# A recurrent mixing stage on one core: its low-rank products side by side on TensorE

## The chip, the cores and the metric

The kernel runs on one core of one Trainium2 chip. Its time is the device time of one execution in microseconds (us); three timed executions of the kernel before gave 1431.78, 1437.53 and 1438.78, median 1437.53. All times below are in us unless they say ns. The engines are PE (TensorE matmul; PEld is its weight load), DVE (VectorE), ACT (ScalarE), POOL (GpSimd) and SP (SyncE, which issues transfers).

## The reference

Four layers follow one another on x of 16 sequences, 512 tokens, 128 channels, all in float32: an RWKV-6 mixing layer, a small routed feed-forward layer, a minimal GRU and a mixture of experts, each followed by a residual and a layer norm. Only the first matters here. Cut to its first half:

```
dxa    = shift(x) - x
xm     = x + dxa * miu_x
lora_h = tanh(xm @ A_lora).reshape(b, t, 5, 32)          # A_lora: 128 x 160
miu    = lambda_ + einsum('btfi,fic->fbtc', lora_h, B_lora)   # five products over 32
w_in, k_in, v_in, r_in, g_in = x + dxa * miu
k, v, r = k_in @ Wk.T, v_in @ Wv.T, r_in @ Wr.T
g      = silu(g_in @ Wg.T)
w      = td_miu + tanh(w_in @ td_A) @ td_B                # 128 -> 64 -> 128
decay  = exp(-exp(w))
# then, per head of 64 channels, the scan S = diag(decay) S + k^T v, y = r (S + u k^T v)
```

## The kernel before, in words

Activations lie channel by token: 128 partitions, 512 tokens of one sequence. The network is a software pipeline of four stages, `mix` (everything in the box above), `wkv` (the scan, done in blocks of 64 tokens by seven levels of masked products), `ffn` (router and feed-forward) and `gru` (GRU, the experts' router and the scatter of its rows). In turn i, stage `mix` works on sequence i, `wkv` on i-1, `ffn` on i-2 and `gru` on i-3; there are 19 turns, 16 of them with a mix stage. A turn has 17 steps. Every engine walks through the steps in the same way, and in a step through the live stages in a fixed order, mix, wkv, ffn, gru; PE alone takes gru, mix, ffn, wkv in steps 0 to 6. That order is the whole schedule: engines are in order and wait for semaphores. After the turns come the experts and the last layer norm, which the change does not touch.

What the prediction speaks of, with the lines of the profile:

- `mix` on PE. Step 2 multiplies x_mixed with the first 128 columns of A_lora (L677) and with the last 32 (L678); ACT takes tanh of both. Steps 3 to 7 hold one 32-row product each for the five mixes f0 to f4 (L690), into the PSUM banks mix0 and mix1 in turn; DVE adds lambda and multiplies with dx (L1062), POOL adds x (L1289). Step 8 is the decay's first product (L694), step 9 its second (L697) and the key product (L699), step 11 the receptance product (L703), step 13 values, step 16 the gate.
- `wkv`. In steps 0 to 6 PE makes a level's 16 small products (L732), DVE copies them under a mask (L1102) and scales total, receptance and key for the next level (L1090 to L1092). Step 7 has the last half level (L742), steps 8 to 10 the state products (L765) and the state on DVE (L1121, then L771 on PE), step 11 the group norm's first product (L776).
- `ffn` and `gru` share DVE and POOL: POOL's power operations (L1283) for the router and the norms, POOL's eight scatters per sequence (L1330), DVE's router sums (L1160 to L1166), DVE's x of the third norm (L1237), PE's broadcast of a norm's factor (L659).

A float32 product is two instructions on PE in the trace, so x2 is one product.

Of the kernel before, what the change touches and what calls it, by code (L numbers as in the profile page):

```python
# [17 lines left out]
F32 = mybir.dt.float32  # L18
# [41 lines left out]
def build_network(nc, x_t, params, masks, experts, out):  # L60
    with ExitStack() as ctx:
# [135 lines left out]
        class Top2:  # L197


            def __init__(self, tag):  # L200
# [15 lines left out]
        bank = {n: ctx.enter_context(nc.psum_tensor(n, [P, T], F32))  # L216
                for n in ("mix0", "mix1", "ffn0", "ffn1", "gru0", "gru1")}
# [4 lines left out]
        mix0, mix1 = bank["mix0"], bank["mix1"]  # L222
        ffn0, ffn1, gru0, gru1 = bank["ffn0"], bank["ffn1"], bank["gru0"], bank["gru1"]

        sem = sems(
            "passed params_in masks_in zeroed_slots zeroed_parts cleared alpha_tanh setup_dve setup_pe setup_done"

# [381 lines left out]
        def _(sp):  # L609
            sp.dma_start(par[:, :], params).then_inc(sem["params_in"], 16)  # L610
            sp.dma_start(mask[:, :, :], masks).then_inc(sem["masks_in"], 16)
            empty_slots = slots_in.rearrange("(n p r) c -> n p r c", p=P, r=16)
# [31 lines left out]
        def _(pe):  # L644
# [27 lines left out]
            def mix(step, j):  # L672
                if step == 2:
                    pe.wait_ge(sem["gate_ready"], j)
                    pe.wait_ge(sem["value_ready"], 3 * j)
                    pe.wait_ge(sem["x_mixed_ready"], j + 1)
                    mm(mix0[:, :], p("lora_a", 0, P), x_mixed[:, :], start=True, stop=True)  # L677
                    mm(mix1[0:RANK, :], p("lora_a", P), x_mixed[:, :], start=True, stop=True).then_inc(sem["lora_ps"], 1)  # L678
                if 3 <= step <= 7:
                    f = step - 3  # L680
                    ps = (mix0, mix1)[f % 2]
# [4 lines left out]
                    if f < 4:  # L686
                        lhs, rhs = p("lora_b")[f * RANK:(f + 1) * RANK], lora[f * RANK:(f + 1) * RANK, :]
                    else:
                        lhs, rhs = p("lora_b4", parts=RANK), lora4[:, :]
                    mm(ps[:, :], lhs, rhs, start=True, stop=True).then_inc(sem["miu_ps"], 1)  # L690
# [9 lines left out]
                if step == 11:  # L700
                    pe.wait_ge(sem["exp_w_ready"], j + 1)
                    pe.wait_ge(sem["mixed_ready"], MIXES * j + 4)
                    mm(mix0[:, :], p("wr"), mixed[:, 3, :], start=True, stop=True).then_inc(sem["r_ps"], 1)  # L703
# [173 lines left out]
        def _(act):  # L877
# [7 lines left out]
            def mix(step, j):  # L885
                if step == 2:
                    act.wait_ge(sem["lora_ps"], j + 1)
                    f(lora[:, :], mix0[:, :], ACT.Tanh).then_inc(sem["lora_ready"], 1)
                    f(lora4[:, :], mix1[0:RANK, :], ACT.Tanh).then_inc(sem["lora_ready"], 1)
                if step == 8:  # L890
                    act.wait_ge(sem["td_ps"], j + 1)
                    f(td_hid[:, :], mix0[0:TD, :], ACT.Tanh).then_inc(sem["td_ready"], 1)
# [538 lines left out]
```

## Time and profile before

| | |
|---|---|
| timed executions, median of 3 (lowest, highest) | 1437.53 (1431.78, 1438.78) |
| profiled execution, first to last instruction | 1432.9 |
| what lies around that span | not in the profile; the median is 4.6 above it |
| busy: PE, DVE, POOL, ACT | 1114.7 (78%), 881.7 (62%), 621.2 (43%), 534.9 (37%) |
| the five 32-row products (L690), 160 records | 118.7 busy, 847 ns each |
| mean granted clock of TensorE | 0.839 of full speed |

The page gives busy time, span and groups; the timeline gives single instructions with the idle time before them and who ended it. A full turn takes some 65 us. A busy PE is not a PE that sets the pace: which engine waits for which, stretch by stretch of a turn, is read from the timeline. The granted clock has two levels in this trace, 1.0 and 0.5 of 2.4 GHz.

### The profile page before, as it was taken

The page shows a single profiled execution, that of the slowest core. Times are in us where ns is not written, and L with a number is a line of the kernel's source. Part 1 is how long each engine was busy: PE and PEld are TensorE (multiplying, and loading weights), DVE is VectorE, ACT ScalarE, POOL GpSimd, SP SyncE. Part 2 cuts the span into 40 slices and gives each one's busy share as a digit, 9 for nine tenths or more (in the row PEclk, how much of TensorE's full clock was granted, in tenths as well). Part 3 has the DMA queues.
Part 4 walks back from the last instruction along what each step waited for, and adds up shares of the span by engine and source line. Part 5 has one row for each costly group of instructions (what it writes and reads, how often), then busy time and mean ns, then how long its engine had stood idle before and what let it go on. Part 6 is the DMA issues. An engine that isn't in the chain of part 4 may idle for free. (4 is left out here: it accounts for less than half of the span.)

```text
span 1432.9 us, 24608 instructions
## 1 busy us (share of the span) xinstructions
PE 1114.7 (78%) x8462; PEld 687.6 (48%) x8462; DVE 881.7 (62%) x2549; ACT 534.9 (37%) x971; POOL 621.2 (43%) x500
## 2 busy tenths in 40 slices
PE   5878888888878788878888888887756299999900
PEld 1444454445545354444445454544532278888700
DVE  3446757566665758576666658575534267777645
ACT  1223232323333232423233232423221178888715
POOL 1223416254352616253353616153341326666666
PEclk8787897979898898989898888979775599999955
DMA  9900000101000000000010100001000023333156
GB/s 187 165 23 9 28 27 22 32 13 37 7 37 8 36 29 22 29 15 37 7 37 7 37 29 22 26 11 48 3 9 3 24 60 97 86 108 100 56 185 183
DMA packets 48461, 68.15 MB, mean 48 GB/s; under 512 B 6390, under 2 KB 31296, under 8 KB 48288
## 3 DMA queue, kind: packets, MB, share of 16 engines
q1 hardware_dynamic: 31776, 48.40, 13.9%
q0 software_dynamic: 8192, 14.97, 3.2%
q10 hardware_dynamic: 8448, 4.20, 1.0%
q8 instruction: 25, 0.41, 0.1%
q14 instruction: 20, 0.16, 0.0%
HBM read 31.49 MB, written 38.01 MB: 49 GB/s over the span
## 5 line engine op out<-in xcount | busy, mean ns | idle before, releaser
L1330 POOL DMA_INDIRECT slots_in<-x_rows,slot_scatter x128 | 130.8, 1022 | 142.6 <-DVE x_rows L1270 100.1
L489 POOL DMA_INDIRECT parts<-tile_out,tile_dest x128 | 137.3, 1073 | 97.1 <-issue 66.2
L1283 POOL TENSOR_TENSOR gn_rstd<-gn_var,powers 128x8 f32<-128x8 f32 x16 | 26.5, 1656 | 269.4 <-DVE gn_var L1129 269.4
L1289 POOL TENSOR_TENSOR mixed<-mixed,x_in 128x512 f32<-128x512 f32 x80 | 89.3, 1121 | 104.5 <-DVE mixed L1062 104.2
L690 PE MATMUL mix<-lora,par 32*128 32x512 f32 x160 | 118.7, 847 | 12.9 <-ACT lora L879 11.8
L443 DVE TENSOR_TENSOR act_low<-act_h,act_high 128x512 fp32r<-128x512 f32 x128 | 85.4, 688 | 56.0 <-ACT act_high L393 56.0
L1283 POOL TENSOR_TENSOR ln_rstd<-ln_var,powers 128x4 f32<-128x4 f32 x48 | 48.7, 1015 | 151.8 <-DVE ln_var L1140 104.8
L732 PEld LDWEIGHTS wkv_banks<-recep,key 64*64 64x64 f32 x3072 | 63.1, 153 | 86.4 <-issue 85.1
L1102 DVE COPY_PREDICATED att<-mask,wkv_banks 128x512 f32<-128x512 uint32 x112 | 81.0, 724 | 38.1 <-PE wkv_banks L732 33.8
L1283 POOL TENSOR_TENSOR rc<-rc_sq,powers 128x32 f32<-128x32 f32 x16 | 87.7, 5480 | 23.9 <-DVE rc_sq L1156 23.7
L1062 DVE SCALAR_TENSOR_TENSOR mixed<-mix,par,dx 128x512 f32<-128x512 f32 x80 | 59.3, 743 | 45.6 <-PE mix L690 45.6
L732 PE MATMUL wkv_banks<-recep,key 64*64 64x64 f32 x3072 | 76.9, 246 | 8.6 <-DVE key L1092 5.3
L393 ACT CAST act_high<-act_h 128x512 fp32r<-128x512 f32 x128 | 76.0, 622 | 0.0
L879 ACT ACTIVATE att_off<-wkv_banks 64x512 f32<-64x512 f32 x16 | 9.4, 590 | 144.6 <-PE wkv_banks L742 144.6
L879 ACT ACTIVATE tanh_h<-ffn,small 128x512 f32<-128x512 f32 x32 | 22.0, 687 | 97.7 <-PE ffn L812 97.7
L879 ACT ACTIVATE wkv_sq<-wkv_banks 128x512 f32<-128x512 f32 x32 | 19.1, 597 | 95.0 <-PE wkv_banks L789 55.5
L1092 DVE TENSOR_TENSOR key<-key,total 128x256 f32<-128x256 f32 x96 | 53.8, 561 | 0.0
L412 ACT ACTIVATE act_h<-wkv_banks,expert_par 128x512 f32<-128x512 f32 x64 | 43.1, 688 | 28.3 <-PE wkv_banks L375 28.3
L345 PE MATMUL gru<-act_high,w_high 128*128 128x512 f32 x128 | 53.0, 414 | 0.0
L659 PE MATMUL gru<-par,ln_rstd 128*128 128x128 f32 x128 | 23.0, 335 | 36.9 <-POOL ln_rstd L1283 36.9
L347 PE MATMUL gru<-act_high,w_low 128*128 128x512 f32 x128 | 50.3, 393 | 0.0
L346 PE MATMUL gru<-act_low,w_high 128*128 128x512 f32 x128 | 50.0, 391 | 0.0
(286 smaller groups left out, 2913.0 us busy)
## 6 DMA issues: line engine op xcount, KB each, us to landing
slots_in<-empty_slot SPq DMA_DIRECT2D x8, 1040.0 KB, 22.9
tile_in<-slots_in SPq DMA_DIRECT2D x32, 260.0 KB, 2.6
parts<-no_output SPq DMA_DIRECT2D x16, 512.0 KB, 3.7
part_in<-parts SPq DMA_DIRECT2D x16, 512.0 KB, 4.7
expert_par<-experts SPq DMA_DIRECT2D x8, 514.5 KB, 4.4
x_in<-x_t SPq DMA_DIRECT2D x16, 256.0 KB, 2.7
x_res<-x_t SPq DMA_DIRECT2D x16, 256.0 KB, 2.9
out_dram<-y_out ACTq DMA_DIRECT2D x16, 256.0 KB, 2.6
```

The costliest lines, as they stand in the source:

```text
L345: mm(down_bank[:, :], w2_of(w_high, s, k), act_high[:, b, k, :], start=(k == 0), stop=False)
L393: nc.scalar.copy(act_high[:, b, m, :], act_h[:, b, m, :]).then_inc(sem["act_high_ready"], 1)
L443: v.tensor_tensor(act_low[:, b, m, :], act_h[:, b, m, :], act_high[:, b, m, :], ALU.subtract).then_inc(sem["act_split_ready"], 1)
L489: nc.gpsimd.indirect_dma_start(parts, bass.IndirectOffsetOnAxis(ap=tile_dest[:, u, r:r + 1], axis=0), tile_out[:, b, r, :], None, bounds_c ...
L690: mm(ps[:, :], lhs, rhs, start=True, stop=True).then_inc(sem["miu_ps"], 1)
L732: last = mm(by_head[q * 64:q * 64 + 64, h, c, :], key[h * 64:h * 64 + 64, tok], right[h * 64:h * 64 + 64, tok], start=True, stop=True)
L1062: stt(mixed[:, f, :], (mix0, mix1)[f % 2][:, :], p("lam", f, f + 1), dx[:, :], ALU.add, ALU.mult).then_inc(sem["mixed_part"], 1)
L1092: tt(k, k, right, ALU.mult).then_inc(sem["level_scaled"], 1)
L1102: v.copy_predicated(att[:, :, :, :], mask[:, step, :].unsqueeze(1).unsqueeze(1).to_broadcast([P, HEADS, SUB, 64]), by_head).then_inc(sem[" ...
L1283: return g.tensor_tensor(out, in_, powers[:, which, 0:n], ALU.pow)
L1289: g.tensor_tensor(mixed[:, f, :], mixed[:, f, :], x_in[:, 1:T + 1], ALU.add).then_inc(sem["mixed_ready"], 1)
L1330: g.indirect_dma_start(slots_in, bass.IndirectOffsetOnAxis(ap=slot_scatter[:, 2 * c + n:2 * c + n + 1], axis=0), x3_rows[:, n, c, :], None ...
```

## The change

Five edits in the mix stage, all for one sequence at a time:

- the last 32 columns of A_lora are multiplied in four blocks of 128 tokens; block c goes to partitions 32c to 32c+31 of one bank, and ACT takes tanh of the four blocks one by one;
- f0 and f1 stand next to each other in step 3, f2 and f3 in step 5; f4 stays in step 7. Each pair lies on different rows of the array and goes to different banks;
- the decay's first product is made in two halves of 256 tokens, to partitions 0 to 63 and 64 to 127 of one bank, so that ACT's tanh covers 128 partitions and 256 columns;
- its second product is made in two halves that read partitions 0 to 63 and 64 to 127 and write different banks; td_b therefore lies twice in SBUF, brought by two more transfers at the start. ACT's exp reads the first halves of both banks;
- since mix1 now holds half of the decay, the key product waits for the exp and moves from step 9 to step 11, ahead of the receptance product.

On PE, in the middle of a turn (steps 3 to 7), the order before; `mix<-lora` are f0 to f4, `wkv_banks` the level products, `gru` and `ffn` the other stages:

```order
L690 MATMUL mix<-lora,par 128x512
L812 MATMUL ffn<-val,par 128x512
L732 MATMUL wkv_banks<-recep,key 64x64 x16
L849 MATMUL gru<-x,par 128x512
L850 MATMUL gru<-hidden,folded 128x512
L690 MATMUL mix<-lora,par 128x512
L732 MATMUL wkv_banks<-recep,key 64x64 x16
L650 MATMUL gru<-par,gru_sq 128x1 x4
L690 MATMUL mix<-lora,par 128x512
L812 MATMUL ffn<-val,par 128x512
L732 MATMUL wkv_banks<-recep,key 64x64 x16
L659 MATMUL gru<-par,ln_rstd 128x128 x4
```

Before, the fourth product (f3) and the next level product follow the last row shown. The same stretch after the change:

```order
L697 MATMUL mix_banks<-lora,par 128x512 x2
L828 MATMUL ffn<-val,par 128x512
L748 MATMUL wkv_banks<-recep,key 64x64 x16
L865 MATMUL gru<-x,par 128x512
L866 MATMUL gru<-hidden,folded 128x512
L748 MATMUL wkv_banks<-recep,key 64x64 x16
L657 MATMUL gru<-par,gru_sq 128x1 x4
L697 MATMUL mix_banks<-lora,par 128x512 x2
L828 MATMUL ffn<-val,par 128x512
L748 MATMUL wkv_banks<-recep,key 64x64 x16
L666 MATMUL gru<-par,ln_rstd 128x128 x4
L748 MATMUL wkv_banks<-recep,key 64x64 x16
```

f1 has moved up past four groups of products of other stages, f3 past three; behind the broadcast (L659 before, L666 after) the level product now follows at once.

On PE in steps 9 to 11, before: the decay's second product, the key product, the state products, the router's, the receptance product and the group norm's:

```order
L697 MATMUL mix<-td_hid,par 128x512
L699 MATMUL mix<-mixed,par 128x512
L765 MATMUL wkv_banks<-value,key_rows 128x128 x3
L816 MATMUL ffn<-par,expert_w 24x128 x4
L771 MATMUL wkv_banks<-recep,state 128x128 x3
L822 MATMUL ffn<-expert_wt,exact 128x512 x2
L703 MATMUL mix<-mixed,par 128x512
L776 MATMUL wkv_banks<-y_sb,par 128x512
```

And after:

```order
L712 MATMUL mix_banks<-td_hid,td_b 128x256 x2
L781 MATMUL wkv_banks<-value,key_rows 128x128 x3
L832 MATMUL ffn<-par,expert_w 24x128 x4
L787 MATMUL wkv_banks<-recep,state 128x128 x3
L838 MATMUL ffn<-expert_wt,exact 128x512 x2
L717 MATMUL mix_banks<-mixed,par 128x512
L719 MATMUL mix_banks<-mixed,par 128x512
L792 MATMUL wkv_banks<-y_sb,par 128x512
```

The key product (L699 before, L717 after) has moved behind four groups of products; the decay's second is two products of 256 columns. The diff, cut to its core:

```diff
+        td_b = sb("td_b", [P, P])
...
-        td_hid = sb("td_hid", [TD, T])
+        td_hid = sb("td_hid", [P, T // 2])
...
+        mix_banks = ctx.enter_context(nc.psum_tensor("mix_banks", [P, 2 * T], F32))
+        mix0, mix1 = mix_banks[:, 0:T], mix_banks[:, T:2 * T]
+        w_halves = mix_banks[:, :].rearrange("p (b t) -> p b t", b=2)[:, :, 0:T // 2]
...
+            for n in range(2):
+                sp.dma_start(td_b[n * TD:(n + 1) * TD, :], params[0:TD, td_from:td_from + P]).then_inc(sem["td_b_in"], 16)
...
-                    mm(mix1[0:RANK, :], p("lora_a", P), x_mixed[:, :], start=True, stop=True).then_inc(sem["lora_ps"], 1)
-                if 3 <= step <= 7:
-                    f = step - 3
...
-                    if f == 0:
-                        pe.wait_ge(sem["lora_ready"], 2 * j + 2)
-                    if f >= 2:
-                        pe.wait_ge(sem["mixed_part"], MIXES * j + f - 1)
...
+                    for c in range(SUB):
+                        last = mm(mix1[c * RANK:(c + 1) * RANK, 0:P], p("lora_a", P), x_mixed[:, c * P:(c + 1) * P], start=True, stop=True)
+                    last.then_inc(sem["lora_ps"], 1)
+                if step in (3, 5):
+                    first = step - 3
+                    if first == 0:
+                        pe.wait_ge(sem["lora_ready"], 5 * j + 5)
                     else:
+                        pe.wait_ge(sem["mixed_part"], MIXES * j + 2)
+                    for f, ps in ((first, mix0), (first + 1, mix1)):
+                        rows = slice(f * RANK, (f + 1) * RANK)
+                        mm(ps[:, :], p("lora_b")[rows], lora[rows, :], start=True, stop=True).then_inc(sem["miu_ps"], 1)
+                if step == 7:
+                    pe.wait_ge(sem["mixed_part"], MIXES * j + 3)
+                    mm(mix0[:, :], p("lora_b4", parts=RANK), lora4[:, :], start=True, stop=True).then_inc(sem["miu_ps"], 1)
...
-                    mm(mix0[0:TD, :], p("td_a"), mixed[:, 0, :], start=True, stop=True).then_inc(sem["td_ps"], 1)
+                    for n in range(2):
+                        last = mm(mix0[n * TD:(n + 1) * TD, 0:T // 2], p("td_a"), mixed[:, 0, n * T // 2:(n + 1) * T // 2], start=True, stop=True)
+                    last.then_inc(sem["td_ps"], 1)
                 if step == 9:
                     pe.wait_ge(sem["td_ready"], j + 1)
-                    mm(mix0[:, :], p("td_b", parts=TD), td_hid[:, :], start=True, stop=True).then_inc(sem["w_ps"], 1)
+                    pe.wait_ge(sem["td_b_in"], 32)
+                    for n, ps in enumerate((mix0, mix1)):
+                        half = slice(n * TD, (n + 1) * TD)
+                        last = mm(ps[:, 0:T // 2], td_b[half, :], td_hid[half, :], start=True, stop=True)
+                    last.then_inc(sem["w_ps"], 1)
+                if step == 11:
+                    pe.wait_ge(sem["exp_w_ready"], j + 1)
                     pe.wait_ge(sem["mixed_ready"], MIXES * j + 2)
                     mm(mix1[:, :], p("wk"), mixed[:, 1, :], start=True, stop=True).then_inc(sem["k_ps"], 1)
...
-                    f(lora4[:, :], mix1[0:RANK, :], ACT.Tanh).then_inc(sem["lora_ready"], 1)
+                    for c in range(SUB):
+                        f(lora4[:, c * P:(c + 1) * P], mix1[c * RANK:(c + 1) * RANK, 0:P], ACT.Tanh).then_inc(sem["lora_ready"], 1)
...
-                    f(exp_w[:, :], mix0[:, :], ACT.Exp, bias=p("td_miu")).then_inc(sem["exp_w_ready"], 1)
+                    f(exp_w[:, :].rearrange("p (b t) -> p b t", b=2), w_halves, ACT.Exp, bias=p("td_miu")).then_inc(sem["exp_w_ready"], 1)
```

## Rows read from the trace of the kernel before

**Rows 1.** The page's head and PE's line: busy us, share, instructions.

```profile
span 1432.9 us, 24608 instructions
...
PE 1114.7 (78%) x8462; PEld 687.6 (48%) x8462; DVE 881.7 (62%) x2549; ACT 534.9 (37%) x971; POOL 621.2 (43%) x500
```

**Rows 2.** Timeline, POOL, one turn: start, us, engine, line, operation, [idle before <- releaser].

```profile
603.01 1.05 POOL L1330 DMA_INDIRECT slots_in<-x_rows,slot_scatter  x1 [5.79 <-DVE x_rows L1270]
...
613.33 5.48 POOL L1283 TENSOR_TENSOR rc<-rc_sq,powers 128x32 f32<-128x32 f32 x1
...
625.39 2.13 POOL L1289 TENSOR_TENSOR mixed<-mixed,x_in 128x512 f32<-128x512 f32 x2
```

**Rows 3.** Timeline, DVE, the same turn, steps 4 to 6.

```profile
618.84 0.22 DVE L1160 TENSOR_REDUCE rc_sum<-rc 128x8 f32<-128x64 f32 x1 [0.92 <-POOL rc L1283]
...
623.83 0.42 DVE L1092 TENSOR_TENSOR key<-key,total 128x256 f32<-128x256 f32 x1
625.54 0.75 DVE L1062 SCALAR_TENSOR_TENSOR mixed<-mix,par,dx 128x512 f32<-128x512 f32 x1 [1.30 <-PE mix L690]
626.79 0.73 DVE L1102 COPY_PREDICATED att<-mask,wkv_banks 128x512 f32<-128x512 uint32 x1 [0.49 <-PE wkv_banks L732]
...
627.82 0.42 DVE L1092 TENSOR_TENSOR key<-key,total 128x256 f32<-128x256 f32 x1
```

**Rows 4.** Timeline, PE, the same turn, step 6.

```profile
622.62 1.13 PE L659 MATMUL gru<-par,ln_rstd 128*128 128x128 f32 x8 [2.68 <-POOL ln_rstd L1283]
...
625.44 1.13 PE L732 MATMUL wkv_banks<-recep,key 64*64 64x64 f32 x32
```

**Rows 5.** Timeline, PE, the same turn, steps 8 to 11.

```profile
636.50 1.06 PE L650 MATMUL gru<-par,x 128*128 128x8 f32 x8 [0.89 <-DVE x L1237]
...
637.98 1.12 PE L697 MATMUL mix<-td_hid,par 64*128 64x512 f32 x2
639.03 1.12 PE L699 MATMUL mix<-mixed,par 128*128 128x512 f32 x2
640.00 0.83 PE L765 MATMUL wkv_banks<-value,key_rows 128*128 128x128 f32 x6
...
642.63 0.94 PE L771 MATMUL wkv_banks<-recep,state 128*128 128x128 f32 x6 [1.37 <-DVE state L1121]
...
644.15 1.82 PE L703 MATMUL mix<-mixed,par 128*128 128x512 f32 x2
...
647.48 0.79 PE L826 MATMUL ffn<-x,folded 128*128 128x512 f32 x1
```

**Rows 6.** Timeline, PE: the first turn, and a norm's broadcast into 64-partition halves.

```profile
21.42 1.13 PE L690 MATMUL mix<-lora,par 32*128 32x512 f32 x4 [1.22 <-ACT lora L879]
...
654.24 1.09 PE L659 MATMUL wkv_banks<-par,gn_rstd 128*64 128x128 f32 x16
```

**Rows 7.** Timeline, ACT: both tanh of the low-rank products, and a very short operation.

```profile
607.01 1.05 ACT L879 ACTIVATE lora<-mix 128x512 f32<-128x512 f32 x2
...
635.88 0.20 ACT L879 ACTIVATE ffn_ratio<-ffn_gap 128x4 f32<-128x4 f32 x1 [1.75 <-DVE ffn_gap L1180]
```

**Rows 8.** Timeline of the third turn, POOL's two adds and DVE beside them.

```profile
106.58 2.14 POOL L1289 TENSOR_TENSOR mixed<-mixed,x_in 128x512 f32<-128x512 f32 x2
...
106.91 0.85 DVE L1163 SCALAR_TENSOR_TENSOR rc_cen<-rc_sum,rc 128x64 f32<-128x64 f32 x1
107.79 1.01 DVE L1164 TENSOR_TENSOR rc_sq<-rc_cen 128x64 f32<-128x64 f32 x1
...
108.84 0.22 DVE L1165 TENSOR_REDUCE rc_sum<-rc_sq 128x8 f32<-128x64 f32 x1
```

**Rows 9.** Timeline of the second turn, in which only mix and wkv run.

```profile
46.09 1.54 PE L678 MATMUL mix<-x_mixed,par 128*32 128x512 f32 x2
...
48.46 0.72 DVE L1102 COPY_PREDICATED att<-mask,wkv_banks 128x512 f32<-128x512 uint32 x1 [2.41 <-PE wkv_banks L732]
```

**Rows 10.** Windows: stretch, length, PE, PEld, DVE, ACT, POOL busy, granted clock, DMA, GB/s.

```profile
644.50:647.70 3.20, 3.20 (x5) 1.23 (x4) 2.82 (x14) 0.00 (x0) 0.00 (x0) 0.50 0.00 0
```

More of the change, by code:

```diff
@@ L216, in build_network @@
         bank = {n: ctx.enter_context(nc.psum_tensor(n, [P, T], F32))
-                for n in ("mix0", "mix1", "ffn0", "ffn1", "gru0", "gru1")}
+                for n in ("ffn0", "ffn1", "gru0", "gru1")}
+        mix_banks = ctx.enter_context(nc.psum_tensor("mix_banks", [P, 2 * T], F32))
+        mix0, mix1 = mix_banks[:, 0:T], mix_banks[:, T:2 * T]
+        w_halves = mix_banks[:, :].rearrange("p (b t) -> p b t", b=2)[:, :, 0:T // 2]
         wkv_banks = ctx.enter_context(nc.psum_tensor("wkv_banks", [P, 2 * T], F32))
@@ L221, in build_network @@
         by_head = wkv_banks[:, :].rearrange("p (h n t) -> p h n t", h=HEADS, t=64)[:, :, 0:SUB, :]
-        mix0, mix1 = bank["mix0"], bank["mix1"]
         ffn0, ffn1, gru0, gru1 = bank["ffn0"], bank["ffn1"], bank["gru0"], bank["gru1"]
         sem = sems(
-            "passed params_in masks_in zeroed_slots zeroed_parts cleared alpha_tanh setup_dve setup_pe setup_done"
+            "passed td_b_in params_in masks_in zeroed_slots zeroed_parts cleared alpha_tanh setup_dve setup_pe setup_done"
             " x_in_loaded dx_ready x_mixed_ready lora_ps lora_ready miu_ps mixed_part mixed_ready"
@@ L610, in _ @@
             sp.dma_start(par[:, :], params).then_inc(sem["params_in"], 16)
+            td_from = col["td_b"][0]
+            for n in range(2):
+                sp.dma_start(td_b[n * TD:(n + 1) * TD, :], params[0:TD, td_from:td_from + P]).then_inc(sem["td_b_in"], 16)
             sp.dma_start(mask[:, :, :], masks).then_inc(sem["masks_in"], 16)
@@ L677, in mix @@
                     mm(mix0[:, :], p("lora_a", 0, P), x_mixed[:, :], start=True, stop=True)
-                    mm(mix1[0:RANK, :], p("lora_a", P), x_mixed[:, :], start=True, stop=True).then_inc(sem["lora_ps"], 1)
-                if 3 <= step <= 7:
-                    f = step - 3
-                    ps = (mix0, mix1)[f % 2]
-                    if f == 0:
-                        pe.wait_ge(sem["lora_ready"], 2 * j + 2)
-                    if f >= 2:
-                        pe.wait_ge(sem["mixed_part"], MIXES * j + f - 1)
-                    if f < 4:
-                        lhs, rhs = p("lora_b")[f * RANK:(f + 1) * RANK], lora[f * RANK:(f + 1) * RANK, :]
-                    else:
-                        lhs, rhs = p("lora_b4", parts=RANK), lora4[:, :]
-                    mm(ps[:, :], lhs, rhs, start=True, stop=True).then_inc(sem["miu_ps"], 1)
+                    for c in range(SUB):
[5 more added lines that the diff above has]
+                        pe.wait_ge(sem["lora_ready"], 5 * j + 5)
+                    else:
+                        pe.wait_ge(sem["mixed_part"], MIXES * j + 2)
[5 more added lines that the diff above has]
+                    mm(mix0[:, :], p("lora_b4", parts=RANK), lora4[:, :], start=True, stop=True).then_inc(sem["miu_ps"], 1)
                 if step == 8:
@@ L693, in mix @@
                     pe.wait_ge(sem["mixed_ready"], MIXES * j + 1)
-                    mm(mix0[0:TD, :], p("td_a"), mixed[:, 0, :], start=True, stop=True).then_inc(sem["td_ps"], 1)
+                    for n in range(2):
+                        last = mm(mix0[n * TD:(n + 1) * TD, 0:T // 2], p("td_a"), mixed[:, 0, n * T // 2:(n + 1) * T // 2], start=True, stop=True)
+                    last.then_inc(sem["td_ps"], 1)
                 if step == 9:
                     pe.wait_ge(sem["td_ready"], j + 1)
-                    mm(mix0[:, :], p("td_b", parts=TD), td_hid[:, :], start=True, stop=True).then_inc(sem["w_ps"], 1)
+                    pe.wait_ge(sem["td_b_in"], 32)
[5 more added lines that the diff above has]
+                    pe.wait_ge(sem["exp_w_ready"], j + 1)
                     pe.wait_ge(sem["mixed_ready"], MIXES * j + 2)
                     mm(mix1[:, :], p("wk"), mixed[:, 1, :], start=True, stop=True).then_inc(sem["k_ps"], 1)
-                if step == 11:
-                    pe.wait_ge(sem["exp_w_ready"], j + 1)
                     pe.wait_ge(sem["mixed_ready"], MIXES * j + 4)
@@ L888, in mix @@
                     f(lora[:, :], mix0[:, :], ACT.Tanh).then_inc(sem["lora_ready"], 1)
-                    f(lora4[:, :], mix1[0:RANK, :], ACT.Tanh).then_inc(sem["lora_ready"], 1)
+                    for c in range(SUB):
+                        f(lora4[:, c * P:(c + 1) * P], mix1[c * RANK:(c + 1) * RANK, 0:P], ACT.Tanh).then_inc(sem["lora_ready"], 1)
                 if step == 8:
                     act.wait_ge(sem["td_ps"], j + 1)
-                    f(td_hid[:, :], mix0[0:TD, :], ACT.Tanh).then_inc(sem["td_ready"], 1)
+                    f(td_hid[:, :], mix0[:, 0:T // 2], ACT.Tanh).then_inc(sem["td_ready"], 1)
                 if step == 10:
                     act.wait_ge(sem["w_ps"], j + 1)
-                    f(exp_w[:, :], mix0[:, :], ACT.Exp, bias=p("td_miu")).then_inc(sem["exp_w_ready"], 1)
+                    f(exp_w[:, :].rearrange("p (b t) -> p b t", b=2), w_halves, ACT.Exp, bias=p("td_miu")).then_inc(sem["exp_w_ready"], 1)
                     act.wait_ge(sem["exp_w_ready"], j + 1)
```

## The prediction

> **What bounds the kernel now.** I read the busy shares first, then the waits, then one turn of the pipeline (599 to 664 us) engine by engine in the timeline, and last the granted clock. PE is busy 78% of a span of 1432.9 us [rows 1], which looks like a PE bound. The timeline of the turn says otherwise: three engines take turns at setting the pace, and in two of the three stretches PE is not it.
>
> Stretch one ends at 618.84. POOL issues eight scatters from 603.01 and then runs one power operation until 613.33 + 5.48 = 618.81 [rows 2]; DVE reaches its router sums early and waits 0.92 for it [rows 3]. Nothing that PE does sooner before this point can shorten the turn, and 0.92 is spare.
>
> Stretch two, 618.84 to 636.50, is DVE's: its operations stand end to end, with two waits for PE in it: 1.30 for the fourth mix product and 0.49 for the level product queued behind that [rows 3]. It ends where PE waits 0.89 for DVE's x [rows 5].
>
> Stretch three, 636.50 to the next turn, is PE's, in program order, with short waits such as the 1.37 for DVE's state at 642.63 [rows 5].
>
> **The change part by part.** *Do neighbours overlap in full precision?* In the first turn, where nothing stood between them, two 32-row products (four passes) took 1.13 together [rows 6]; a single product of 512 columns takes 1.05 from its start to the next one's (637.98 to 639.03) [rows 5]. Column blocks: eight products of 128 columns into 64-partition halves took 1.09 [rows 6], where 1024 columns one after another would take 2.1. So I price a pair at 1.1, the four 128-column blocks at 0.3 to 0.5, and a pair of 256-column halves at 0.53. Bounds: half the time (0.53) and no gain (1.05).
>
> *The 32-column product* saves 0.55 to 0.75 of PE per turn, in stretch one. ACT gets four short tanh for one long. The two old ones took 1.05 together, one of four columns takes 0.20 [rows 7]; four lie between 0.8 and 2.1, I take 0.9, so the first mix product comes 0.3 to 0.4 later. Both are covered by POOL's 0.92. Cost and gain: 0. If ACT took the upper end, up to 0.7 of it could show.
>
> *The pair f0, f1* now lies wholly in step 3: PE has one product less in step 4, before 618.84. Gain 0, same cover.
>
> *The pair f2, f3* is where a stall goes. f3 now stands before POOL's ln_rstd (PE waits 2.68 for that at 622.62) and no longer between the broadcast and the last level product (step 6) [rows 4]. The level product can start when DVE's key scale ends, 623.83 + 0.42 = 624.25, instead of 625.44. DVE starts its masked copy 1.35 after the level product's start (626.79 - 625.44), so at 625.7, some 1.1 earlier than 626.79. What is late next? The three scales behind the copy read two SBUF operands each. POOL runs its adds for f2 and f3 back to back from 625.39 to 627.52 [rows 2]; before, they lay beside DVE's wait and its copy, now they lie beside the scales. The trace has this very meeting once: at 106.58 POOL runs two adds in 2.14, and DVE's two small two-operand operations beside them take 0.85 and 1.01, the first ending between the adds, the second just after the last, while a reduce with one operand takes 0.22 [rows 8]. So each side gets the port when the other's current instruction ends. Put here: copy until 626.33, first scale held to 626.45, second add until about 627.65, then two scales of 0.42 that follow at 0.34: 628.4. Before, the scales ended at 627.82 + 0.42 = 628.24 [rows 3]. I take a gain of 0 (ends: 0.2 lost, 1.2 gained). Everything up to 636.50 is DVE's, so the halved first decay product, which lies beside DVE's work there, gives nothing either.
>
> The Trainium skill, page "SBUF — State Buffer", section "SBUF: two separate sides", says that the port pair shared by GpSimd and VectorE is locked for the whole instruction by whoever starts first. It does not say who comes next; if VectorE, once in, kept the pair for all three scales, they would end near 627.2 and stretch two would give 1.0 a turn, which is rival B. The row at 107.79, held although 106.91 had just got in, speaks against it.
>
> *The second decay product in halves* is in stretch three, PE's own: 1.05 becomes 0.53, 0.52 gained.
>
> *The key product moves* from before the state products (639.03, 0.97 long) to behind the exp wait [rows 5]. The state products start 1.5 earlier (638.5 for 640.00), and so do DVE's state and the 1.37 hole; the 0.97 is paid again before the receptance product. No engine gets work in the hole, so the move is 0. The added wait is for ACT's exp; queued behind it on PE stand the key, receptance and group norm products. What covers it: the exp can run once the decay product is done, and PE then still has the state products, the hole and the router's spread ahead of that wait. If that cover went, the rest of the exp, at most one ACT operation, would show.
>
> *Setup*: two small transfers ahead of the masks on SP's queue; taken as 0, at most 1 once.
>
> *Sum.* Turns 2 to 15 (14 of the 16 with a mix stage) run the router chain: 14 x 0.52 = 7.3. Turn 0 ends on a transfer and gives 0. Turn 1 has no router yet: there DVE waits 2.41 for the level product behind a 32-column product of 1.54 [rows 9]; about 1.0 of it goes, and 0.5 in its last part: 1.5. Together 8.8: span 1424.1. The median of the timed runs, 1437.53, lies 4.6 above this span; kept, the time is 1428.7.
>
> **The rivals.**
> B, the port leaves DVE its lead: 1.0 more in 14 turns, 1428.7 - 14 = 1414.7. For it: DVE's three scales are issued without waits between. Against: rows 8.
>
> C, the clock (slower): PE's work shrinks, its holes do not. In 644.5 to 647.7 the granted clock is 0.50, the lower of its two levels (1.2 GHz), soon after the 1.37 wait; receptance and group norm products then take 3.33 (644.15 to 647.48) against 2 x 0.97 [rows 5, 10]. That is 1.4. If the thinner stretch 619 to 632 leaves the clock low past 636.50, or a second low stretch falls into PE's own part, a turn loses 1.4 and wins 0.52. It decides from 0.52 a turn on: 14 x 0.88 = 12.3 more, less turn 1's 1.5: 1448. Against it: a low stretch in DVE's part costs nothing. [...]
>
> D, no overlap, halves and pairs one after another: 1437.5, no change. Against: rows 6. A weaker form: passes of one product finish before the neighbour's start, three quarters of the time; then 0.26 a turn, 1432.
>
> E, the shifted work takes the low stretch out of PE's part: 1.4 more in 14 turns, 1409. For it: key, receptance and group norm products now stand dense behind each other.
>
> **How the numbers follow.** This forecast 0.48 (its own range 1422 to 1436 with the 3.5 either way that the runs scatter), B 0.12, C 0.18, D 0.09, E 0.13. The range reaches to E and C: 1408 to 1447. A change of 0.5% (7.2 us) is what can be told from none. Faster than 1430.3: two thirds of the forecast, all of B and E, 0.58. Slower than 1444.7: most of C, 0.15. The rest, 0.27, within.
>
> **What would show it.** Right: two adjacent 32-row products within 1.1 to 1.2; DVE's wait for POOL grown to about 2; no DVE wait for PE's fourth mix product, and in its place one scale of over 1.0 in step 6; decay halves within 0.55; state products 1.5 earlier after x, the group norm product 0.5 earlier; turns 0.5 shorter. Wrong: scales of 0.42 right after the copy (B), low clock in PE's own part in more or fewer places (C, E), pairs of 2.1 (D).

## The result, and the profile after

The kernel after is slower by 0.9%: median 1449.39 (1442.09 to 1468.12) against 1437.53 (1430.56 to 1440.37) of the kernel before on the same chip, a ratio of 1.009, interval 1.0054 to 1.0125. One of its seven executions, 1468.12, is a slow one (1.8% above the fastest) and is left out of the ratio. The forecast was 1428.7, range 1408 to 1447. The profiled execution took 1454.73. Its head, against [rows 1]: PE's busy time falls by 23.0, and still the span grows by 19.6.

```profile
span 1452.5 us, 24994 instructions
PE 1091.7 (75%) x8622; PEld 709.1 (49%) x8622; DVE 898.5 (62%) x2549; ACT 539.4 (37%) x1019; POOL 622.4 (43%) x500
```

The mean granted clock is 0.811, against 0.839 before. Turn by turn (start of POOL's power operation to the next one's) the kernel before takes 64.5 to 66.1 in twelve steady turns. After, from the fifth steady turn on, one and the same program takes two lengths in turn: 69.55, 63.6, 69.55, 63.6. To see where they part, I cut a turn at four places: the power operation's start, the decay's first product, the logits product after x (PE's own part begins here), the feed-forward's sum. Columns: the stretch, its length, busy time of each engine, the granted clock, DMA. The kernel before:

```profile
613.30:630.80 17.50, 13.64 (x141) 6.79 (x139) 13.20 (x35) 2.94 (x5) 12.60 (x8) 0.80 0.01 4
630.80:636.50 5.70, 4.81 (x53) 2.73 (x53) 5.32 (x17) 1.28 (x3) 3.35 (x3) 0.70 0.17 46
636.50:647.48 10.98, 9.61 (x39) 5.37 (x40) 6.16 (x29) 3.96 (x7) 0.00 (x0) 0.86 0.00 0
647.48:678.20 30.72, 25.01 (x234) 14.84 (x233) 18.12 (x52) 12.46 (x23) 11.80 (x11) 0.99 0.11 41
```

The kernel after, first a short turn, then a long one:

```profile
689.80:708.23 18.43, 11.51 (x148) 6.46 (x143) 15.69 (x35) 3.38 (x6) 12.91 (x9) 0.87 0.01 4
708.23:713.85 5.62, 4.68 (x56) 3.41 (x56) 5.24 (x16) 1.08 (x3) 3.30 (x3) 0.59 0.12 47
713.85:722.90 9.05, 7.69 (x41) 4.94 (x42) 5.62 (x26) 3.96 (x7) 0.00 (x0) 1.00 0.00 0
722.90:753.40 30.50, 25.06 (x241) 15.14 (x240) 18.65 (x55) 12.96 (x26) 11.78 (x11) 0.95 0.11 41
753.40:770.81 17.41, 11.57 (x140) 6.52 (x139) 14.03 (x35) 2.94 (x5) 12.93 (x9) 0.79 0.01 4
770.81:776.43 5.62, 5.02 (x55) 3.71 (x56) 5.24 (x16) 1.08 (x3) 3.30 (x3) 0.50 0.19 47
776.43:791.58 15.15, 14.20 (x40) 8.77 (x41) 7.62 (x37) 3.96 (x7) 0.00 (x0) 0.51 0.00 0
791.58:823.00 31.42, 26.96 (x240) 16.28 (x238) 16.44 (x42) 12.52 (x26) 11.83 (x12) 0.88 0.11 40
```

The third line of each four decides: 10.98 before at a clock of 0.86, 9.05 in the short turn at 1.00, 15.15 in the long one at 0.51. The second line shows where it starts: before, the clock comes back during it (0.70); in the long turn it stays at 0.50. The low stretch runs from 764.1 to 791.4, 27.3 long, against 10.2 (624.0 to 634.2) before. In the short turn it runs from 706.0 to 712.9. In all three the clock falls ahead of the decay's first product, by 6.7 in the long turn, 6.8 before and 2.2 in the short turn, so that product doesn't bring the fall. The long turn and the one before begin alike and differ in when the clock comes back.

The decay's first product in the kernel before, and what follows it:

```profile
630.80 1.97 PE L694 MATMUL mix<-mixed,par 128*64 128x512 f32 x2 [1.19 <-DVE mixed L1062]
632.70 0.90 PE L749 MATMUL wkv_banks<-par,key 128*128 128x128 f32 x3
```

The long turn of the kernel after on PE, from DVE's part into PE's own:

```profile
762.73 1.13 PE L666 MATMUL gru<-par,ln_rstd 128*128 128x128 f32 x8 [2.98 <-POOL ln_rstd L1300]
764.45 1.13 PE L748 MATMUL wkv_banks<-recep,key 64*64 64x64 f32 x32 [0.60 <-issue]
765.51 2.07 PE L700 MATMUL mix_banks<-lora,par 32*128 32x512 f32 x2
770.81 1.12 PE L705 MATMUL mix_banks<-mixed,par 128*64 128x256 f32 x4 [1.43 <-DVE mixed L1079]
772.46 0.88 PE L765 MATMUL wkv_banks<-par,key 128*128 128x128 f32 x3 [0.53 <-DVE key L1109]
776.43 1.88 PE L657 MATMUL gru<-par,x 128*128 128x8 f32 x8
779.18 1.23 PE L712 MATMUL mix_banks<-td_hid,td_b 64*128 64x256 f32 x4
783.79 1.65 PE L787 MATMUL wkv_banks<-recep,state 128*128 128x128 f32 x6 [0.95 <-DVE state L1138]
786.52 2.08 PE L717 MATMUL mix_banks<-mixed,par 128*128 128x512 f32 x2
788.38 1.92 PE L719 MATMUL mix_banks<-mixed,par 128*128 128x512 f32 x2
790.09 1.66 PE L792 MATMUL wkv_banks<-y_sb,par 128*128 128x512 f32 x2
```

And the same products of PE's own part in the short turn:

```profile
713.85 1.06 PE L657 MATMUL gru<-par,x 128*128 128x8 f32 x8 [0.41 <-DVE x L1254]
715.33 0.70 PE L712 MATMUL mix_banks<-td_hid,td_b 64*128 64x256 f32 x4
715.96 0.94 PE L781 MATMUL wkv_banks<-value,key_rows 128*128 128x128 f32 x6
718.69 0.94 PE L787 MATMUL wkv_banks<-recep,state 128*128 128x128 f32 x6 [1.36 <-DVE state L1138]
720.22 1.13 PE L717 MATMUL mix_banks<-mixed,par 128*128 128x512 f32 x2
721.18 1.02 PE L719 MATMUL mix_banks<-mixed,par 128*128 128x512 f32 x2
```

Row by row the long turn's products in PE's own part take 1.8 to 1.9 times as long and wait for nothing new; the one wait there (0.95) is shorter than the short turn's 1.36. No wait explains the 6.1 between 15.15 and 9.05; the clock does.

One wait is new ahead of PE's own part. Before, the whole first product (1.97) lasts until the products behind it can start. The halves take 1.12, and then PE waits 0.53 for DVE's key (772.46): part of what was taken from PE has become a gap. It stands in every steady turn of after, short or long.

### The profile page after: what moved, and what is told of

Read it like the earlier page. It is cut to its first block and busy times, and to the rows that moved or that the text cites. A ratio compares the mean times of both kernels' runs of the same rounds, so it can differ in the third digit from the quotient of the medians.

```text
span 1452.5 us, 24994 instructions
## 1 busy us (share of the span) xinstructions
PE 1091.7 (75%) x8622; PEld 709.1 (49%) x8622; DVE 898.5 (62%) x2549; ACT 539.4 (37%) x1019; POOL 622.4 (43%) x500
## 5 line engine op out<-in xcount | busy, mean ns | idle before, releaser
L748 PEld LDWEIGHTS wkv_banks<-recep,key 64*64 64x64 f32 x3072 | 66.4, 161 | 83.7 <-issue 82.5
L748 PE MATMUL wkv_banks<-recep,key 64*64 64x64 f32 x3072 | 80.0, 254 | 28.1 <-issue 15.3
L1079 DVE SCALAR_TENSOR_TENSOR mixed<-mix_banks,par,dx 128x512 f32<-128x512 f32 x80 | 59.0, 740 | 12.3 <-PE mix_banks L697 10.3
L1109 DVE TENSOR_TENSOR key<-key,total 128x256 f32<-128x256 f32 x96 | 64.1, 668 | 0.0
L697 PE MATMUL mix_banks<-lora,par 32*128 32x512 f32 x128 | 44.4, 776 | 21.9 <-ACT lora L895 20.4
L666 PE MATMUL gru<-par,ln_rstd 128*128 128x128 f32 x128 | 22.0, 326 | 42.3 <-POOL ln_rstd L1300 42.3
## 6 DMA issues: line engine op xcount, KB each, us to landing
slots_in<-empty_slot SPq DMA_DIRECT2D x8, 1040.0 KB, 20.5
```

The costliest lines, as they stand in the source:

```text
L748: last = mm(by_head[q * 64:q * 64 + 64, h, c, :], key[h * 64:h * 64 + 64, tok], right[h * 64:h * 64 + 64, tok], start=True, stop=True)
L1109: tt(k, k, right, ALU.mult).then_inc(sem["level_scaled"], 1)
```

## The experiments

Times are medians; ratios are to the kernel before, run on the same chip. The table gives means over twelve steady turns of each profiled execution, cut at the end of POOL's power operation and at the logits product; "low" is time at a granted clock of 0.50. "Past x" counts those of the twelve turns in which the low stretch of DVE's part lasts over 1 us beyond the logits product's start. "Gap" is PE's wait for DVE's key behind the decay's first product. The profiled executions of e1 (1449.9) and e12 (1428.6) lie 9 above and 6 below their medians.

| kernel | median | ratio (95%) | turn | to logits | PE's own part | low in it | past x | gap |
|---|---|---|---|---|---|---|---|---|
| before | 1437.5 | 1 | 65.00 | 18.13 | 46.87 | 4.65 | 0 | 0 |
| after | 1449.4 | 1.009 (1.0054 to 1.0125) | 66.17 | 18.02 | 48.14 | 12.85 | 6 | 0.53 |
| e3 low-rank half alone | 1435.2 | 0.9995 (0.9976 to 1.0014) | 64.82 | 17.84 | 46.98 | 8.41 | 0 | 0 |
| e4 decay half alone | 1478.6 | 1.029 (1.0266 to 1.0315) | 68.45 | 18.44 | 50.01 | 12.95 | 8 | 0.60 |
| e6 e3 + key late | 1439.7 | 1.0027 (1.0001 to 1.0054) | 65.05 | 18.26 | 46.78 | 9.48 | 0 | 0 |
| e5 after, key early | 1466.2 | 1.0202 (1.0159 to 1.0245) | 66.55 | 18.04 | 48.51 | 12.40 | 6 | 0.53 |
| e12 after, first halves twice | 1434.4 | 0.9982 (0.9962 to 1.0002) | 64.06 | 17.97 | 46.09 | 7.89 | 0 | 0 |
| e13 e4, first halves twice | 1439.4 | 1.0022 (0.9999 to 1.0046) | 65.19 | 18.80 | 46.39 | 4.72 | 0 | 0 |
| e14 e5, first halves twice | 1444.7 | 1.0044 (1.0021 to 1.0066) | 65.46 | 18.12 | 47.34 | 9.32 | 0 | 0 |
| e1 after, two products before the broadcast | 1440.5 | 0.9992 (0.9964 to 1.0021) | 66.21 | 17.96 | 48.26 | 13.11 | 5 | 0.53 |
| e8 after, extra product before the first halves | 1474.4 | none | 67.96 | 18.21 | 49.75 | 17.44 | 0 | 0.11 to 0.48 |
| e9 after, extra product after x | 1454.9 | 1.015 (1.0106 to 1.0193) | 66.55 | 18.25 | 48.29 | 11.12 | 6 | 0.53 |
| e2 before, two products before the broadcast | 1436.1 | 0.9987 (0.9967 to 1.0007) | 64.91 | 17.96 | 46.95 | 4.65 | 0 | 0 |
| e7 e3 + key in the wait for state | 1411.3 | 0.9835 (0.981 to 0.9861) | 63.14 | 18.00 | 45.14 | 6.54 | 0 | 0 |
| e10 before + key in the wait for state | 1416.5 | 0.9857 (0.9826 to 0.9888) | 63.81 | 18.74 | 45.07 | 2.81 | 0 | 0 |
| e11 e7 + two products before the broadcast | 1413.1 | 0.9828 (0.9799 to 0.9857) | 63.15 | 18.10 | 45.05 | 6.59 | 0 | 0 |

The part up to the logits product hardly moves (17.84 to 18.80); the differences arise in PE's own part. The last two columns go together: the low stretch lasts past x only in kernels with the gap, and in no kernel whose first product is whole or issued twice. e8 is apart, and is told below.

### Which half of the change

**e3**, the decay's products and the key product as before:

```diff
-  two halves of td_a, two halves of td_b, key product in step 11
+  mm(mix0[0:TD, :], p("td_a"), mixed[:, 0, :], ...)                        # step 8
+  mm(mix0[:, :], p("td_b", parts=TD), td_hid[:, :], ...); key product       # step 9
```

> Only the low-rank half of the change: column blocks and four tanh, pairs f0/f1 and f2/f3. The decay's two products are whole again and the key product is back right behind them, ahead of the state products. Theory C1 (f3's 1.8 taken out of the stretch behind the broadcast is what leaves the clock low into PE's own part): low stretches of over 20 stay, turns alternate, 1440 to 1455. Theory C2 (PE's own part lost its full-width start, decay product and key product, so that the clock is not raised there): the low stretch ends as before, at the latest in PE's first products after x, and the time is 1418 to 1437. Rival S with the chain of tanh and pairs as its cause: 1445 to 1455 without long low stretches.

Measured 1435.2: no difference, no low stretch over 13.7 in the steady turns. C1 falls. The time is within C2's range, 1418 to 1437.

**e4**, the low-rank products as before:

```diff
-  column blocks, four tanh, f0/f1 in step 3, f2/f3 in step 5
+  one 32-column product, one tanh, f0 to f4 in steps 3 to 7
```

> Only the decay half of the change: both decay products in halves and the key product behind the exp; the low-rank products f0 to f4, the 32-column product and ACT's tanh as before. Theory C1: f3 is back behind the broadcast, the clock rises in time as before, 14 x 0.5 = 7 less than before, 1422 to 1437. Theory C2: the thinned start of PE's own part leaves the clock low there, 1443 to 1460, with low stretches of over 20. Rival S with the key product behind the exp as its cause: slower by up to 1 a turn, 1437 to 1452, with a wait of PE for ACT's exp and no long low stretch.

Measured 1478.6, 2.9% slower and above every range given, with low stretches of 20.5 to 34.1 in nine of the twelve turns; in the turn from 633.4 PE waits for DVE's state as before (1.37) and not for the exp. The loss is the decay half's and it is clock; S has no such wait to show.

### Which edit of the decay half

**e6**, e3 with the key product moved behind the exp as in after:

```diff
-  step 9:  key product behind td_b
+  step 11: key product behind the exp wait
```

> The kernel with only the low-rank half of the change (1435.2) plus one edit: the key product moves behind the exp as in after, the decay's products stay whole. The decay half by itself cost 2.9 per cent; this splits it. Theory M (the move alone takes the full-width work away from the start of PE's own part): low stretches of over 20 come back, 1445 to 1475. Theory H (the halves do it; the move is neutral in work): 1433 to 1440, low stretches of 10 to 14 as before. If both are needed: some turns long, 1440 to 1447.

1439.7: the move costs about 0.3% (1.0027 against e3's 0.9995; the intervals overlap), and no low stretch over 13.7 begins in DVE's part. H, but not yet which halves.

**e5**, the key product early again, made possible by second halves that share a bank one after the other:

```diff
-  for n, ps in enumerate((mix0, mix1)): mm(ps[:, 0:T // 2], td_b[half, :], ...)
+  for n in range(2):
+      if n == 1: pe.wait_ge(sem["w_ps"], 2 * j + 1)
+      mm(mix0[:, n * T // 2:(n + 1) * T // 2], td_b[half, :], ...).then_inc(sem["w_ps"], 1)
+  key product here, no longer in step 11
```

> The kernel after, but with the decay's second halves one after the other into one bank (the second waits for the first), which frees the other bank: the key product is back where it was before the change, right behind them. The decay's first product stays in halves. Theory TA (the halved first product thins the stretch in which the clock of the kernel before comes back, 0.8 to 1.1 in place of 1.97): long low stretches stay, 1443 to 1465. Theory TB (the thin start of PE's own part, halves side by side and no key product, keeps the clock low): 1433 to 1442, low stretches of 10 to 14.

1466.2, just above TA's range, with low stretches of 20.5 in every second turn. So neither the second halves side by side nor the late key product is needed for the loss; what e5 still shares with after, and e6 does not, is the halved first product (its second product is also in halves, but in turn they are no shorter than a whole):

```profile
718.13 1.12 PE L705 MATMUL mix_banks<-mixed,par 128*64 128x256 f32 x4 [1.44 <-DVE mixed L1080]
723.75 1.88 PE L657 MATMUL gru<-par,x 128*128 128x8 f32 x8
726.50 2.49 PE L714 MATMUL mix_banks<-td_hid,td_b 64*128 64x256 f32 x4
728.92 2.07 PE L716 MATMUL mix_banks<-mixed,par 128*128 128x512 f32 x2
```

1.12 at the low clock, where the whole product took 1.97 (630.80 in the kernel before), and then the logits at 1.88, still low. No run has the first product halved and the second whole.

**e12**, after with nothing changed but that the first halves are issued twice:

```diff
-  for n in range(2):      # td_a halves
+  for n in (0, 1, 0, 1):
```

> The kernel after with the decay's first two halves issued twice over (the same result twice): 0.5 more of PE work at the full clock, 1.0 at the lower one, in DVE's part. Theory TA: the clock comes back in time, turns become 62 to 64, 1395 to 1430. Theory TB: long turns stay, 1443 to 1460. By work alone at most 0.5 a turn, 7 more, 1456.

1434.4: more work on PE, 15 less time than after, and no difference to before. It misses TA's range of 1395 to 1430 from above, for the steady turns take 63.4 to 65.5 and not 62 to 64. Compare like with like, a turn in which the clock falls as early as in the long turn of after (at 880.2, 0.7 behind the broadcast's start, against 1.3). The first product is 1.98 again, no gap follows, and the clock is back at 893.9:

```profile
887.63 1.98 PE L705 MATMUL mix_banks<-mixed,par 128*64 128x256 f32 x8 [1.43 <-DVE mixed L1079]
889.53 0.90 PE L765 MATMUL wkv_banks<-par,key 128*128 128x128 f32 x3
893.39 1.28 PE L657 MATMUL gru<-par,x 128*128 128x8 f32 x8
```

The same turn by stretch, from the first product to x and on to the feed-forward's sum; the second line has 9.28 at 0.97, where the long turn of after had 15.15 at 0.51:

```profile
887.63:893.39 5.76, 5.76 (x59) 4.19 (x59) 5.35 (x17) 1.08 (x3) 3.29 (x3) 0.50 0.18 46
893.39:902.67 9.28, 7.91 (x42) 5.15 (x42) 5.51 (x25) 3.96 (x7) 0.00 (x0) 0.97 0.00 0
```

A fall 4.5 to 5.5 behind the power operation's end comes in five steady turns of each of the two kernels. In after the clock stays low for 27.3 in four of them; in e12 for 13.7 in all five.

**e13** and **e14** make that same edit in e4 and in e5.

> The decay half alone (1478.6, low stretches of 20 to 34) with the decay's first two halves issued twice over. Theory TA: low stretches of over 20 go from most turns, 1425 to 1445. If the cause there is the thin start of PE's own part: 1470 to 1485.

> The kernel with the second halves one after the other and the key product early (1466.2), with the decay's first two halves issued twice over. Theory TA: the low stretches of 20.5 in every second turn become 10 to 14, turns 64.5 to 65.5, 1433 to 1448. If the waiting second half costs by itself: 14 x 0.3 to 0.6 more than before, 1441 to 1446 with the low stretches gone. If another cause: 1460 to 1475.

1478.6 becomes 1439.4 and 1466.2 becomes 1444.7; steady turns keep no low stretch over 20.5 and 17.1, and in PE's own part low time falls from 12.95 to 4.72 and from 12.40 to 9.32. In none of the three does a low stretch last past x. Three kernels, the same cure. e14's remaining 0.4% fits the upper part of what the waiting second half was given. Issuing the halves twice adds work and closes the gap at once; no run adds the one without the other.

### Extra work elsewhere

**e1** and **e2** put two products that are thrown away into PE's wait before the third norm's broadcast, in after and in before:

```diff
   pe.wait_ge(sem["ln3_cen_ready"], j + 1)
+  for n in range(2): mm(gru0[:, :], p("ident"), par[:, 0:T], ...)
   pe.wait_ge(sem["ln3_rstd_ready"], j + 1)
```

> The kernel after, with two extra products of 512 columns (result thrown away) in the bank of the third norm's broadcast, placed where PE waits for POOL's norm factor (2.26 in its short turns, 2.98 in its long ones). They cost about 2 x 0.97 of PE inside that wait, so by their work alone at most 0.3 a turn. After's turns alternate 61.92 and 71.22; in the long ones the granted clock is 0.50 for 27.3 from 1.4 after the broadcast's start, all through PE's own part. Theory C (that wait, with less work behind it than before, drops the clock, and the rest is lost to the clock): low stretches start later or vanish, every turn becomes about 62, 14 x (66.57 - 62) = 64 less, about 1385; half of it if only some turns are cured, 1417. Rival S (the time is lost in the new chain of waits: four tanh, the pair's wait, the key product behind the exp): no change or up to 4 more, 1449 to 1454, with the low stretches where they were or without them.

> The control: the same two extra products in the kernel before, in the same wait (2.68 there). Before has the granted clock at 0.50 for 10.2 to 13.7 a turn in DVE's stretch and for 3.4 in PE's own, which costs 1.4. If the low stretch in DVE's part is free, as the prediction took it, and the filler only removes that one: 1437, no change. If the later drop of 3.4 goes too: 14 x 1.4 = 20 less, 1418. If extra products cost by themselves: up to 14 x 0.3 = 4 more, 1442. A gain as large as in the kernel after (40 or more) would say that the clock in DVE's stretch was never free.

(The 61.92 and 71.22 named for e1 are the turns of 63.6 and 69.55, taken at DVE's router sum.)

e1: 1440.5 (1426.4 to 1466.4), ratio 0.9992 (0.9964 to 1.0021), no different from e12's: in most executions the loss is gone, though not in the profiled one (1449.9), where the gap stands and low stretches of 17.1 and 23.9 remain. So extra work elsewhere in DVE's part helps too, less surely. It is far from 1385. e2: 0.9987 (0.9967 to 1.0007), no difference, although low time up to the logits falls from 13.25 to 8.43 a turn. Low time that ends within DVE's part is indeed free.

**e8**: one such product in the other mix bank, ahead of the decay's first product in after.

```diff
+  pe.wait_ge(sem["mixed_part"], MIXES * j + 4)
+  mm(mix1[:, :], p("ident"), par[:, 0:T], ...)
   pe.wait_ge(sem["mixed_part"], MIXES * j + 5)
```

> The kernel after with one extra product of 512 columns (thrown away) in the other mix bank, where PE waits for DVE before the decay's first product (2.07 in short turns at the full clock, 0.68 and 1.43 in long ones). By its work it fits that wait: 0 to 0.4 a turn, 1449 to 1455. Theory C: the clock is raised from there, the low stretch of 27.3 ends before PE's own part (about 21 earlier), long turns shorten by some 7 to 9 in about half of 14 turns: 1385 to 1405. If the density that counts is that of PE's own part after x: 1445 to 1455, long turns stay.

It took 1446.9 once and 1473.7 to 1479.1 three times: too wide for a ratio, and a loss where 1385 to 1405 or at most 1455 was expected. What happened in the profiled execution (1475.1):

```profile
649.56 2.07 PE L703 MATMUL mix_banks<-par 128*128 128x512 f32 x2
651.56 0.81 PE L707 MATMUL mix_banks<-mixed,par 128*64 128x256 f32 x4
656.69 1.06 PE L657 MATMUL gru<-par,x 128*128 128x8 f32 x8 [1.74 <-DVE x L1256]
658.80 1.65 PE L783 MATMUL wkv_banks<-value,key_rows 128*128 128x128 f32 x6
```

The clock came back early (at 651.9), PE was done early and waited 1.74 for x, and at 658.7 the clock fell again, inside PE's own part, for 10.2. Eleven of its twelve steady turns do this. My theory said that more work before x is enough; here it brought the clock back 4.3 to 5.1 before x, and the low time moved into PE's own part (17.44 a turn). So the amount of work in that stretch is not all that counts. Whether the other executions did the same is open.

**e9**: the same product in after at the start of PE's own part, ahead of the decay's second.

```diff
+  mm(mix1[:, :], p("ident"), par[:, 0:T], ...)
   pe.wait_ge(sem["td_ready"], j + 1)
```

> The kernel after with one extra product of 512 columns (thrown away) at the start of PE's own part, right ahead of the decay's second product, about where the key product stood before the change. By its work alone it costs 0.97 in every turn: 14 x 0.97 = 13.6 more, 1463. Theory C2 (full-width work at that place is what raises the clock): the long low stretches end there, at the latest some 5 into PE's own part, all turns become 62 to 64 and the time falls to 1395 to 1430 in spite of the extra work. Theory H or S (anything else): 1455 to 1465.

1454.9: below the 1463 of the work alone, but none of the promised fall. In the profiled execution the low stretches do end 5.1 to 5.6 into PE's own part, as C2 had it, where four in after end at 15; they still come in six of the twelve turns, and every turn pays for the extra product. C2 is refuted as the main cause: work at that place shortens the low stretch and doesn't keep it out.

### A version that beats both

In the trace of after PE still waits for DVE's state, ahead of a key product that now costs full time later. With the decay whole, the second mix bank is free, and the key product can stand in that wait. **e7**, on e3:

```diff
-  step 9:  key product behind td_b
+  step 10: key product, ahead of the state products
```

> The kernel with only the low-rank half of the change plus one edit: the key product stands between the router's transposes and the state products, where PE waits 1.37 for DVE's state. By its work 0.97 of PE a turn goes into that wait: 14 x 0.97 = 13.6 less than 1435, about 1422, if the clock stays as it was; if the state products before it now start at a low clock (theory M, as strong with a move of two groups as with one of four): 1440 to 1460 with low stretches of over 20.

1411.3, 1.65% faster than before. The key product (L710) fills the wait, which falls from 1.37 to 0.50:

```profile
631.44 1.02 PE L710 MATMUL mix_banks<-mixed,par 128*128 128x512 f32 x2
632.97 0.94 PE L782 MATMUL wkv_banks<-recep,state 128*128 128x128 f32 x6 [0.50 <-DVE state L1133]
```

It gains more than the 14 by work: PE's own part is 1.84 shorter than e3's, and low time in it falls from 8.41 to 6.54.

**e10**, that edit alone on the kernel before, and **e11**, e7 with the two products of e1.

> The kernel before with one edit: the key product stands right ahead of the state products, in PE's wait for DVE's state, nothing else of the change. With the low-rank half this gave 1411.3. If the low-rank half is worth nothing, as alone: 1437 - 24 = 1413 (1408 to 1418). By the hole alone, 14 x 0.97: 1423. If it needs the pairs to keep the clock, as the decay half did (1478.6 without, 1442 to 1449 with): 1425 to 1460.

> The kernel at 1411.3 (low-rank half, key product in the hole) with two extra products in the wait before the broadcast, as in the first filler run. There the two took 9 off the kernel after and 0 off before. The low stretch of 10.2 in DVE's part starts behind that wait; if it is free: 1411 (1408 to 1415). If it is shortened and its end in the decay's first products helps: 1400 to 1408. If the clock only falls elsewhere in PE's own part: 1415 to 1435.

e10: 1416.5; nearly all of e7's gain is the key product's place, and the intervals of the two overlap. e11: 1413.1, ratio 0.9828 (0.9799 to 0.9857), no different from e7, though low time up to the logits falls from 10.24 to 7.36: free again.

## Why the prediction was wrong

**The step that failed** is one sentence on the decay's first product: "Everything up to 636.50 is DVE's, so the halved first decay product, which lies beside DVE's work there, gives nothing either." It gives no time in DVE's part, as said, but it isn't worth nothing: it takes PE work out of the stretch in which the clock comes back and leaves a gap there. Before, the whole product runs 1.97 at 630.80 and the clock rises at 634.2, 2.3 before PE's own part; in the long turn after it is 1.12 at 770.81 with 0.53 of waiting behind it, and the clock rises only at 791.4. e3, e6, e5 and e12 to e14 single out this edit: the low stretch outlasts x in six to eight of twelve turns with the halved product (after, e4, e5) and in none with a whole or doubled one. That the lost work is the reason, and not the gap or the place of the work, is argued; e8, with more work there and a smaller gap, lost time in another way.

**Rival C** was the right kind, with a chance of 0.18, and mis-sized. It names the thinner stretch 619 to 632, in which f3's move takes work away, and e3 shows that this move alone does nothing; and it is priced at the one low stretch that I had seen in PE's own part, 1.4. A long turn loses 15.15 - 9.05 = 6.1 there. That its 1448 lies near the measured 1449.4 is luck: it lets all 14 turns lose 0.88 net, where five of twelve are over 69 and six are under 64.2. The argument against it, that a low stretch in DVE's part costs nothing, is true of one that ends there (e2, e11) and says nothing of when it ends. Nor does a wait such as the 1.37 that C points to bring the drop by itself: the short turn has it (1.36 at 718.69) at a clock of 1.00.

The Trainium skill, page "TensorE: Matmul & The Clock Gate", section "Why this matters for your kernels", asks for a TensorE that is kept busy and for no long idle gaps, and commends small products side by side in the array. The trace of the long turn differs on the first: from 776.43 to 791.58 PE was busy 14.20 of 15.15, with no wait over 0.95, and the clock was 0.51.

The other steps:

- *Products side by side*: right. The pairs take 1.13 for two products, the four column blocks 0.42, the second halves 0.63 to the next product's start (forecast 0.53).

```profile
745.78 0.42 PE L686 MATMUL mix_banks<-x_mixed,par 128*32 128x128 f32 x8
748.79 1.13 PE L697 MATMUL mix_banks<-lora,par 32*128 32x512 f32 x4 [1.28 <-ACT lora L895]
```

- *Cover by POOL in stretch one*: right. The four tanh hold the first pair 0.56 longer, for a forecast of 0.3 to 0.4 (PE waits 1.28 for ACT's tanh at 748.79, and waited 0.72 for it at 608.11 before), and DVE still waits for POOL at 758.94, 1.42 (forecast about 2).
- *The port in stretch two*: right in kind and size; DVE in the long turn:

```profile
758.94 0.22 DVE L1177 TENSOR_REDUCE rc_sum<-rc 128x8 f32<-128x64 f32 x1 [1.42 <-POOL rc L1300]
764.27 0.74 DVE L1079 SCALAR_TENSOR_TENSOR mixed<-mix_banks,par,dx 128x512 f32<-128x512 f32 x1
765.79 0.73 DVE L1119 COPY_PREDICATED att<-mask,wkv_banks 128x512 f32<-128x512 uint32 x1 [0.78 <-PE wkv_banks L748]
766.52 0.41 DVE L1108 TENSOR_TENSOR recep<-recep,total 128x256 f32<-128x256 f32 x1
766.85 1.31 DVE L1109 TENSOR_TENSOR key<-key,total 128x256 f32<-128x256 f32 x1
```

The wait of 1.30 for f3 [rows 3] is gone, and a scale takes 1.31 in its place, beside POOL's two adds (765.49 to 767.88). From the router sum to the scales' end: 768.16 - 758.94 = 9.22, against 628.24 - 618.84 = 9.40. I had the first scale held, it was the third; the gain is 0.2 for a forecast of 0. (In the working, 625.7 for the copy's start should be 624.25 + 1.35 = 625.60; the 626.33 goes by that.)
- *Second decay product 0.52, key product's move 0, state products 1.5 earlier*: right in the short turn. They start 715.96 - 713.85 = 2.11 after the logits product, against 640.00 - 636.50 = 3.50 [rows 5]; the stretch to the feed-forward's sum is 1.93 shorter, which is about the 0.5 and the 1.4 of rival E, for there the clock is 1.00. e6 puts the move at about 0.3%.

So the forecast describes the short turns, with E on top, which had a chance of 0.13; what it lacks is the long ones.

**Open**: what in the halved product keeps the clock low; why one program falls into long and short turns alternately, and why the decay half alone has more long ones (8 of 12 over 69, against 5 of 12 after) although the low-rank half alone is worth nothing. Second halves side by side together with an early key product weren't tried: that needs a third bank in that step.

## What to carry to other kernels

Work on PE beside another engine's stretch isn't always free to remove (e3 removed some at no cost, the kernels with the halved product lost 0.9% to 2.9%): look at when the granted clock rises again, which products run just before that, and what part of PE's own work follows. Before thinning such a product, try the reverse test, the same product issued twice: where the kernel gets faster, look for the price in the clock. And of a stretch with both a wait and a movable product, moving the product into the wait (1.4% here in one edit) was worth more than making products shorter.

## What the runs showed of the hardware

- The clock stayed at 0.50 for 27.3 while PE was busy most of that time (14.20 of the last 15.15), and came back at 791.4 during products of 512 columns on all rows.
- More PE work, 1.97 for 1.12 a turn at the lower clock, made three kernels 1.1% to 2.6% faster (e12 to e14, ratios to the kernel before on the same chip).
- More work is no cure by itself: 2.07 more a turn just ahead of the same product (e8) brought the clock back sooner, it fell again for 10.2 in PE's own part, and three of four executions took over 1473.
- A low stretch that ends before PE sets the pace costs nothing: 13.25 against 8.43 a turn without a difference (e2), 10.24 against 7.36 (e11).
- The same program alternated between two turn lengths, 63.6 and 69.55, within one execution.
